# One attention and mixture-of-experts kernel: another order of the work at the end of attention

## The chip, the core and the metric

The kernel runs on one core of a Trainium2 chip. The core has five engines that take their instructions in order and meet through semaphores: TensorE (PE: matmuls and transposes into PSUM banks), VectorE (DVE), ScalarE (ACT), GpSimd (POOL) and SyncE (SP, which only issues DMAs here). The metric is the device time of one execution in microseconds (us).

## The reference

Sixteen sequences of 128 rows by 128 columns go through an attention layer and then through a mixture of experts, and the result is added to the input. Cut to what matters here:

```python
# attention, per batch b: 16 heads of 64, one shared key and value head, one null key
xn = ln(x, g_norm); q = l2norm(xn @ Wq) * q_scale; k = l2norm(xn @ Wk) * k_scale
attn = softmax(8 * q @ k.T + bias, axis=-1)          # 128 x 129 per head
y = ln((attn @ v).reshape(b, n, 1024) @ Wout, g_out)  # 128 x 128 per batch
# experts: one shared, seven routed, each row goes to its best two
logits = y @ wr.T + rb
scores, idx = top_k(softmax(logits), 2); scores = scores / scores.sum(-1)
out = x + expert_shared(y) + sum(w[e] * expert_e(y) for the two chosen e)
```

## The kernel before, in words

Each engine's program is written out by hand; there is no scheduler. Attention is a pipeline over the sixteen batches: `run_steps` calls a function `step(t, ...)` for t = 0 to 18 on each engine (NB = 16), and each stage inside it names how many steps back its batch lies: `scores(c, 1)` works on batch t - 1, `mix(c, 2)` on batch t - 2. A batch has four chunks c of four heads. In step t TensorE multiplies queries, then scores (batch t - 1), turns the normalized exponentials (`turn_p`, batch t - 2), mixes them with the values (`mix`) and projects (`project`, batch t - 3, into y). VectorE adds the bias to the scores and finds the row maxima (`scores`, L1000 and L1004), inverts the sums of exponentials (`invert`, L1012), computes the query norms (`norms`, the reciprocal roots of L798 to L804) and keeps y with its statistics (`keep_y`, L1017 and L1018; `gather_y`, L910, makes mean and variance a step later). ScalarE makes the exponentials (`exp`, L671) and evicts the turned chunks and mixes from PSUM (`keep_pT` L686, `keep_oT` L698). GpSimd multiplies a chunk by its inverted sums (`norm_p`, L491, released by `invert`) and adds the mask to the bias (`add_mask`, L482). The order of the calls in `step` is the order on the engine.

At the end y is normalized and routed, in two parts: the first twelve batches (Y_FIRST = 12, three groups of four) and the last four. For the first part VectorE computes the reciprocal roots of the twelve batches' variances (`root_y(0)`, L915 and L798 to L804) at the end of step 15 (t = NB - 1), scales group 0 (`scale_y`, L920) at the end of step 16 and groups 1 and 2 in step 17. TensorE turns the groups (`turn_y`), ScalarE evicts them (`keep_yT`), and TensorE multiplies them with the router weights (`logits`), group 0 in step 17 and groups 1 and 2 in step 18. The router weights are turned through bank 2, scaled by VectorE (L1046) and then announced (`router_kept`). VectorE then chooses the two best experts (`choose(0)`, L927 to L940), TensorE counts (`count(0)`), VectorE ranks (`rank(0)`) and GpSimd sends the rows to DRAM: 24 indirect DMAs for the first part, 8 for the second (L526), one behind the other. Meanwhile the shared expert runs over the sixteen batches; its tiles come first on TensorE, and the routed tiles start when the last sent row has landed and the first tile is loaded back. What VectorE does for the last four batches (`root_y(1)`, `scale_y(3)`) stands in its program behind `rank(0)` and `share_out(0)`, and the shared tiles wait for it.

A PSUM bank is free for the next writer only after its reader is done: this is what `turned_bank` and `y_bank` arrange. In step 17 the four chunks of p are turned into banks 5, 0, 1, 2 and the groups of y into banks 3, 0, 1; each group of y waited until the p chunk in its bank was evicted.

Of the kernel before, what the change touches and what calls it, by code (L numbers as in the profile page):

```python
# [26 lines left out]
def adaln_ffn_kernel(nc: bass.Bass, x, cond, mask, g_norm, wq, wkv, q_scale, k_scale, null_bias, w0, b0, g0,  # L27
                     w1, b1, g1, w2, b2, wout, g_out, shared_gate, shared_up, shared_down, routed_gate, routed_up, routed_down, router_w, router_bias, out):
    NB, S, D = x.shape
# [45 lines left out]
    with ctx:  # L75
# [209 lines left out]

        y_bank = (3, 0, 1, 2)

# [283 lines left out]
        def _(act):  # L571
# [69 lines left out]
            def keep_yT(g):  # L641
                act.wait_ge(y_turned, g + 1)
                nc.scalar.activation(YT[:, g * 512:(g + 1) * 512], bank[y_bank[g]][:, :], ACT.Copy).then_inc(yT_kept, 1)

            def step(t, p, on):
# [47 lines left out]
                def keep_oT(g, back):  # L693
                    if on(back):
# [4 lines left out]
                                             bank[6][:, :].rearrange("p (k s) -> p k s", k=HALF)[:, :, ::-1], ACT.Copy).then_inc(oT_kept, 1)  # L699

                keep_q(0)
                keep_pT(0)
                square_q(0)
                keep_oT(1, 3)
                exp(3, 2)
                if t == 1:
# [7 lines left out]
                if t == 1:  # L714
                    keep_up(act, LATE[2])
                keep_pT(2)
                if t == NB + 1:
                    keep_yT(0)
                exp(1, 1)
# [10 lines left out]
                if t == 1:  # L730
                    keep_expert(act, LATE[3])
                if t == NB + 1:
                    keep_yT(1)
                    keep_yT(2)

# [49 lines left out]
        def _(dve):  # L785
# [194 lines left out]
            def step(t, p, on):  # L980
# [33 lines left out]
                def keep_y():  # L1014
                    if on(3):
                        dve.wait_ge(y_made, t - 2)
                        nc.vector.tensor_copy(y_sb[:, t - 3, :], bank[7][:, 0:D])  # L1017
                        nc.vector.bn_stats(y_bst[:, t - 3, :], bank[7][:, 0:D]).then_inc(y_kept, 1)  # L1018
                        if t > 3:
                            gather_y(t - 4)  # L1020
# [23 lines left out]
                if t == NB + 1:  # L1044
                    dve.wait_ge(router_turned, 1)
                    nc.vector.tensor_scalar(router_wT[:, 0:NE], bank[2][:, 0:NE], gocol[:, 0:1], None, ALU.mult).then_inc(router_kept, 1)  # L1046
                    scale_y(1)
                    scale_y(2)
                if t == NB + 2:
# [14 lines left out]
                if t < 2:  # L1064
                    low_expert(LATE[2 * t + 1])
                invert(2, 1)
                if t == NB - 1:
                    root_y(0)
                if t == NB:
                    scale_y(0)  # L1070

# [93 lines left out]
        def _(pe):  # L1165
# [89 lines left out]
            def turn_y(g):  # L1255
                pe.wait_ge(y_normed, g + 1)
                pe.wait_ge(biased, NCH * NB)
                pe.wait_ge(p_kept, NCH * (NB - 1) + g + 1)
                for b in range(4 * g, 4 * g + 4):
                    last = turn(bank[y_bank[g]][:, (b % 4) * P:(b % 4 + 1) * P], y_sb[:, b, :])  # L1260
                last.then_inc(y_turned, 1)
# [17 lines left out]
            def step(t, p, on):  # L1279
# [39 lines left out]
                def turn_p(c):  # L1319
                    if on(2):  # L1320
# [6 lines left out]
                        if at == 5:  # L1327
                            need(pe, p_kept, n)
                        if at == 2:
                            pe.wait_ge(router_kept, 1)  # L1330
                        for k in range(HC):
# [55 lines left out]
                if t == NB + 1:  # L1387
                    pe.wait_ge(biased, NCH * NB)
                    turn(bank[2][:, 0:NE], router_sb[:, :]).then_inc(router_turned, 1)
                if t == NB + 2:  # L1390
                    logits(1)
                    logits(2)
                project()
                if t == NB + 1:
                    turn_y(0)
                turn_p(2)
# [15 lines left out]
                turn_pn()  # L1412
                if t == NB + 1:
                    turn_y(1)
                    turn_y(2)
                mix(2, 2)
                if t == NB + 1:
                    logits(0)

# [88 lines left out]
```

## Time and profile before

| what | us |
|---|---|
| median of 3 runs (431.12 to 432.34) | 431.64 |
| the profiled execution | 430.97 |
| its span, first to last instruction | 428.8 |
| PE busy | 352.0 (82%) |
| VectorE busy | 290.7 (68%) |
| ScalarE busy | 280.1 (65%) |
| GpSimd busy | 228.9 (53%) |
| mean granted TensorE clock | 0.940 |

The span has three parts: preparation to about 50, attention to about 268, experts to 413, and the final sums and stores. Step 15 of attention starts on VectorE at 229, step 16 at 246, and the shared tiles start on TensorE at 282. Times in rows are counted from the span's start. A granted clock of 1.00 is 2.4 GHz, 0.50 is 1.2 GHz. A busy share is an average over stages with different limits, so the chain of waits of one stretch says more than the table.

### The profile page before, as it was taken

Reading aid. Unit: us, or ns where it says so; the run is one execution under the profiler, and the core shown is the slowest. Engines: PE = TensorE matmul, PEld = TensorE weight load, DVE = VectorE, ACT = ScalarE, POOL = GpSimd, SP = SyncE. Lnnn points to the kernel's source line nnn. Section 1 sums busy time; section 2 is a strip of 40 time slices with the busy share of each in tenths; the row PEclk is TensorE's granted clock in tenths of the full one; section 3 lists DMA queues with packets and bytes.
Section 4 is the critical chain, followed back from the end, with each engine's and each line's share of the span. In section 5 each row is a group of like instructions: output and inputs, shape, how many; then the busy total and the mean of one; then the engine's idle time right before and its main releaser. Section 6 shows DMA issues by size and latency. Waiting matters only on the chain.

```text
span 428.8 us, 10211 instructions
## 1 busy us (share of the span) xinstructions
PE 352.0 (82%) x2921; PEld 291.0 (68%) x2922; DVE 290.7 (68%) x1144; ACT 280.1 (65%) x935; POOL 228.9 (53%) x253
## 2 busy tenths in 40 slices
PE   0286776999999999999999879177999999899930
PEld 0275655677777777777777548166989999899920
DVE  2839385888888888888888884837545555555614
ACT  1385594999999999999999585063554445444410
POOL 5024843688766677678865342277730444443430
PEclk9998995999999999999999969668999999999985
DMA  7917299990000000000000000011121122112118
GB/s 171 265 35 202 69 213 194 206 159 2 2 2 2 3 2 2 3 0 2 3 2 2 2 0 2 12 50 56 52 56 39 51 61 62 50 49 62 36 25 271
DMA packets 39479, 26.54 MB, mean 62 GB/s; under 512 B 4465, under 2 KB 37131, under 8 KB 39439
## 3 DMA queue, kind: packets, MB, share of 16 engines
q1 hardware_dynamic: 33680, 19.55, 21.0%
q0 software_dynamic: 2240, 4.23, 2.9%
q10 hardware_dynamic: 3518, 2.26, 2.1%
q8 instruction: 20, 0.33, 0.3%
q14 instruction: 21, 0.16, 0.1%
HBM read 12.89 MB, written 13.54 MB: 62 GB/s over the span
## 4 chain that ended last, share of the span: by engine, by line
PE 67%; DVE 11%; POOL 7%; issue 6%; DMA 5%; ACT 3%; ACTq 0%; SPq 0%; POOLq 0%; DVEq 0%
PE bank L1171 51%; PE bank L1168 16%; POOL sent_rows L526 7%; DVE p_space L1000 2%; DMA xnT<-result_rows 2%; DMA q_space<-in_L_cond_g_dram 1%; DVE p_space L827 1%; ACT xn L599 1%; DVE low L1004 1%; ACT p_space L671 1%; DVE GL L904 1%; DMA sent_rows<-p_space,row_index 1%; DVE stat L802 1%; DVE stat L803 1%; DMA result_rows<-oT_space,dest_ring 0%
## 5 line engine op out<-in xcount | busy, mean ns | idle before, releaser
L671 ACT ACTIVATE p_space<-p_space,low 128x129 f32<-128x129 f32 x256 | 99.0, 392 | 5.3 <-DVE low L1004 5.3
L491 POOL TENSOR_TENSOR p_space<-p_space,inv 128x516 f32<-128x516 f32 x64 | 67.0, 1048 | 64.4 <-DVE inv L1012 64.4
L1000 DVE SCALAR_TENSOR_TENSOR p_space<-bank,rn,biasm_space 128x129 f32<-128x129 f32 x256 | 72.0, 343 | 22.9 <-PE bank L1171 22.6
L482 POOL TENSOR_TENSOR biasm_space<-bias,madd 128x516 f32<-128x516 f32 x64 | 75.6, 1193 | 7.2 <-DVE p_space L1000 7.1
L532 POOL DMA_INDIRECT result_rows<-oT_space,dest_ring x38 | 37.4, 983 | 61.2 <-DVE dest_ring L1141 61.2
L758 ACT ACTIVATE biasm_space<-bank 128x384 f32<-128x384 f32 x54 | 26.6, 492 | 54.7 <-PE bank L1168 54.7
L671 ACT ACTIVATION_READ_ACCUMULATOR p_space<-p_space,low 128x1 f32 x256 | 48.6, 190 | 0.0
L1168 PE MATMUL bank<-ident,p_space 128*128 128x128 f32 (+1 forms) x272 | 46.4, 288 | 2.1 <-POOL p_space L491 1.8
L1171 PE MATMUL bank<-DT,biasm_space 128*128 (+1 forms) x324 | 45.8, 278 | 1.3 <-ACT biasm_space L758 1.3
L1004 DVE TENSOR_REDUCE low<-p_space 128x4 f32<-128x516 f32 x64 | 44.2, 691 | 2.2
L1171 PEld LDWEIGHTS bank<-DT,biasm_space 128*128 128x128 f32 x324 | 43.4, 193 | 2.2 <-issue 1.8
L1171 PEld LDWEIGHTS bank<-KB,q_space 64*128 64x128 f32 x512 | 33.4, 192 | 16.4 <-issue 10.8
L1171 PE MATMUL bank<-KB,q_space 64*128 64x129 f32 x512 | 42.7, 297 | 1.8 <-DVE p_space L1000 1.8
L686 ACT ACTIVATE pT<-bank 128x512 f32<-128x512 f32 x64 | 37.4, 584 | 8.6 <-PE bank L1171 8.3
L1171 PE MATMUL bank<-GH,yh 128*128 (+1 forms) x108 | 40.5, 375 | 3.0 <-DVE yl L1112 3.0
L1171 PE MATMUL bank<-pT,V 128*64 128x256 f32 x256 | 42.5, 412 | 0.1
L1168 PEld LDWEIGHTS bank<-ident,p_space 128*128 128x128 f32 (+1 forms) x272 | 29.9, 141 | 11.6 <-POOL p_space L491 4.5
L1171 PE MATMUL bank<-xnT,wq_sb 128*128 128x128 f32 x256 | 36.3, 286 | 1.7 <-ACT sq L662 1.7
L1171 PEld LDWEIGHTS bank<-xnT,wq_sb 128*128 128x128 f32 x256 | 31.9, 196 | 7.4 <-issue 5.2
L1171 PE MATMUL bank<-GH,yl 128*128 (+1 forms) x108 | 35.7, 331 | 0.0
L1171 PE MATMUL bank<-GL,yh 128*128 (+1 forms) x108 | 35.6, 330 | 0.0
L1168 PE MATMUL bank<-ident,biasm_space 128*128 128x128 f32 x179 | 30.3, 284 | 3.7 <-DVE biasm_space L877 3.7
(217 smaller groups left out, 676.6 us busy)
## 6 DMA issues: line engine op xcount, KB each, us to landing
sent_rows<-fill_row SPq DMA_DIRECT2D x2, 1950.0 KB, 24.1
sent_rows<-fill_row SPq DMA_DIRECT2D x2, 1885.0 KB, 19.7
q_space<-sent_rows SPq DMA_DIRECT2D x38, 65.0 KB, 1.8
xs<-in_x_dram SPq DMA_DIRECT2D x4, 256.0 KB, 6.7
bias<-bias_rows SPq DMA_DIRECT2D x1, 1024.0 KB, 5.8
xnT<-result_rows ACTq DMA_DIRECT2D x4, 256.0 KB, 6.2
xn<-result_rows SPq DMA_DIRECT2D x4, 256.0 KB, 5.2
out_dram<-xs SPq DMA_DIRECT2D x4, 256.0 KB, 2.4
```

Source lines behind the costliest of these rows:

```text
L482: nc.gpsimd.tensor_tensor(biasm[:, b % 2, heads, :], bias[:, heads, :], madd[:, b:b + 1, :].to_broadcast([P, HC, KEYS]), ALU.add).then_inc ...
L491: nc.gpsimd.tensor_tensor(v, v, spread(inv[:, b % 2, heads], KEYS), ALU.mult).then_inc(p_normed, 1)
L526: nc.gpsimd.indirect_dma_start(out=sent_dram[:, :], out_offset=bass.IndirectOffsetOnAxis(ap=row_index[:, n, b:b + 1], axis=0), in_=send[k] ...
L532: nc.gpsimd.indirect_dma_start(out=result_dram[:, :], out_offset=bass.IndirectOffsetOnAxis(ap=dest_ring[:, m:m + 1], axis=0), in_=result[: ...
L599: last = nc.scalar.activation(xn[:, b, :], xs[:, b, :], ACT.Identity, bias=ma[:, b:b + 1], scale=ra[:, b:b + 1])
L671: last = nc.scalar.activation(v, v, ACT.Exp, bias=low[:, b % 2, h:h + 1], accum_out=den[:, b % 2, h:h + 1])
L686: nc.scalar.activation(pT[:, c % 2, :], bank[turned_bank(t, c)][:, :], ACT.Copy).then_inc(p_kept, 1)
L758: nc.scalar.activation(hT[:, (m - 3) % 2, :], bank[4 + (m - 3) % 2][0:IC, 0:ICH * P], ACT.Copy).then_inc(hT_kept, 1)
L1000: last = nc.vector.scalar_tensor_tensor(Pb[:, q, h, :], src, rn[:, q, h:h + 1], biasm[:, q, h, :], ALU.mult, ALU.add)
L1004: nc.vector.tensor_reduce(low[:, q, c * HC:(c + 1) * HC], Pb[:, q, c * HC:(c + 1) * HC, :], AX_X, ALU.max, negate=True).then_inc(maxed, 1)
L1168: return nc.tensor.transpose(out, in_, ident[0:n, 0:n])
L1171: return nc.tensor.matmul(out, a, b, start=start, stop=stop, skip_group_check=True)
```

## The change

Seven edits in the orders of three engines; GpSimd's and SyncE's orders and the number of instructions stay the same. VectorE: the gathering of the twelfth batch and `root_y(0)` move from the end of step 15 to the end of step 14, `scale_y(0)` from the end of step 16 to the end of step 15, `scale_y(1)` and `scale_y(2)` from the middle of step 17 to the end of step 16. ScalarE, step 17: the last four exponentials come first, and the three evictions of turned groups stand together ahead of the third chunk's. TensorE, step 17: the three turned groups stand together ahead of the projection, and all logits of the first part directly behind it, ahead of the last turns and mixes. The groups of y lie in banks 3, 1, 2 and 6 instead of 3, 0, 1 and 2, and the waits follow: the third group waits for `router_kept`, and the p chunks that are turned into banks 1 and 2 wait until the y groups there are evicted.

```diff
--- before.py
+++ after.py
@@ -283,7 +283,7 @@
             for t in range(NB + STAGES):
                 step(t, t % 2, lambda k, t=t: 0 <= t - k < NB)
 
-        y_bank = (3, 0, 1, 2)
+        y_bank = (3, 1, 2, 6)
 
         def turned_bank(t, c):
 
@@ -698,11 +698,14 @@
                         nc.scalar.activation(oT[:, b % 2, g * HALF * P:(g + 1) * HALF * P].rearrange("p (k s) -> p k s", k=HALF),
                                              bank[6][:, :].rearrange("p (k s) -> p k s", k=HALF)[:, :, ::-1], ACT.Copy).then_inc(oT_kept, 1)
 
+                if t == NB + 1:
+                    exp(3, 2)
                 keep_q(0)
                 keep_pT(0)
                 square_q(0)
                 keep_oT(1, 3)
-                exp(3, 2)
+                if t != NB + 1:
+                    exp(3, 2)
                 if t == 1:
                     keep_across(act, LATE[1])
                 keep_pT(1)
@@ -713,9 +716,10 @@
                 exp(0, 1)
                 if t == 1:
                     keep_up(act, LATE[2])
+                if t == NB + 1:
+                    for g in range(Y_FIRST // 4):
+                        keep_yT(g)
                 keep_pT(2)
-                if t == NB + 1:
-                    keep_yT(0)
                 exp(1, 1)
                 keep_sums()
                 if t < 2:
@@ -729,9 +733,6 @@
                 exp(2, 1)
                 if t == 1:
                     keep_expert(act, LATE[3])
-                if t == NB + 1:
-                    keep_yT(1)
-                    keep_yT(2)
 
             run_steps(act, step)
 
@@ -1016,7 +1017,7 @@
                         dve.wait_ge(y_made, t - 2)
                         nc.vector.tensor_copy(y_sb[:, t - 3, :], bank[7][:, 0:D])
                         nc.vector.bn_stats(y_bst[:, t - 3, :], bank[7][:, 0:D]).then_inc(y_kept, 1)
-                        if t > 3:
+                        if t > 3 and t - 4 != Y_FIRST - 1:
                             gather_y(t - 4)
 
                 def norms():
@@ -1044,8 +1045,6 @@
                 if t == NB + 1:
                     dve.wait_ge(router_turned, 1)
                     nc.vector.tensor_scalar(router_wT[:, 0:NE], bank[2][:, 0:NE], gocol[:, 0:1], None, ALU.mult).then_inc(router_kept, 1)
-                    scale_y(1)
-                    scale_y(2)
                 if t == NB + 2:
                     choose(0)
                 keep_y()
@@ -1064,10 +1063,14 @@
                 if t < 2:
                     low_expert(LATE[2 * t + 1])
                 invert(2, 1)
+                if t == NB - 2:
+                    gather_y(Y_FIRST - 1)
+                    root_y(0)
                 if t == NB - 1:
-                    root_y(0)
+                    scale_y(0)
                 if t == NB:
-                    scale_y(0)
+                    scale_y(1)
+                    scale_y(2)
 
             run_steps(dve, step)
 
@@ -1255,7 +1258,8 @@
             def turn_y(g):
                 pe.wait_ge(y_normed, g + 1)
                 pe.wait_ge(biased, NCH * NB)
-                pe.wait_ge(p_kept, NCH * (NB - 1) + g + 1)
+                if g == Y_FIRST // 4 - 1:
+                    pe.wait_ge(router_kept, 1)
                 for b in range(4 * g, 4 * g + 4):
                     last = turn(bank[y_bank[g]][:, (b % 4) * P:(b % 4 + 1) * P], y_sb[:, b, :])
                 last.then_inc(y_turned, 1)
@@ -1326,8 +1330,8 @@
                         at = turned_bank(t, c)
                         if at == 5:
                             need(pe, p_kept, n)
-                        if at == 2:
-                            pe.wait_ge(router_kept, 1)
+                        if t == NB + 1 and at in y_bank[0:Y_FIRST // 4]:
+                            pe.wait_ge(yT_kept, y_bank.index(at) + 1)
                         for k in range(HC):
                             last = turn(bank[at][:, k * P:(k + 1) * P], Pb[:, p, c * HC + k, 0:S])
                         last.then_inc(p_turned, 1)
@@ -1387,12 +1391,12 @@
                 if t == NB + 1:
                     pe.wait_ge(biased, NCH * NB)
                     turn(bank[2][:, 0:NE], router_sb[:, :]).then_inc(router_turned, 1)
-                if t == NB + 2:
-                    logits(1)
-                    logits(2)
+                    for g in range(Y_FIRST // 4):
+                        turn_y(g)
                 project()
                 if t == NB + 1:
-                    turn_y(0)
+                    for g in range(Y_FIRST // 4):
+                        logits(g)
                 turn_p(2)
                 mix(0, 2)
                 scores(2, 1)
@@ -1410,12 +1414,7 @@
                 if t == 1:
                     expert_across(LATE[3])
                 turn_pn()
-                if t == NB + 1:
-                    turn_y(1)
-                    turn_y(2)
                 mix(2, 2)
-                if t == NB + 1:
-                    logits(0)
 
             run_steps(pe, step)
```

VectorE, from the last reciprocal of step 14 into the scores of step 15 (`rn` and `biasm_space` are the query norms and the masked bias). Before:

```order
L1012 RECIPROCAL inv<-den 128x4 [waits exped]
L1000 SCALAR_TENSOR_TENSOR p_space<-bank,rn,biasm_space 128x129 [waits p_turned,biasm_first,pn_turned,rnorm_made,scored]
L1000 SCALAR_TENSOR_TENSOR p_space<-bank,rn,biasm_space 128x129 x3
L1004 TENSOR_REDUCE low<-p_space 128x4 [waits biased]
L1000 SCALAR_TENSOR_TENSOR p_space<-bank,rn,biasm_space 128x129 [waits p_turned,pn_turned,biasm_first,scored]
```

The same place in the change (its lines are numbered one higher here):

```order
L1013 RECIPROCAL inv<-den 128x4 [waits exped]
L911 BN_AGGR stat<-stat 128x2 [waits y_kept]
L916 TENSOR_SCALAR stat<-stat 128x12 [waits y_gathered]
L799 TENSOR_TENSOR stat<-stat,ints 128x12 [waits dve_step]
L801 TENSOR_TENSOR stat<-ints,stat 128x12 [waits dve_step]
L803 TENSOR_TENSOR stat<-stat 128x12 [waits dve_step]
L804 SCALAR_TENSOR_TENSOR stat<-stat 128x12 [waits dve_step]
L805 SCALAR_TENSOR_TENSOR stat<-stat 128x12 [waits dve_step]
```

The gathering and the roots now stand between that reciprocal and the scores of step 15; the last three rows come twice more before these.

VectorE, from the last reciprocal of step 16 on (`router_wT` are the kept router weights, `xn` holds y). Before:

```order
L1012 RECIPROCAL inv<-den 128x4 [waits exped]
L920 TENSOR_SCALAR xn<-xn,stat 128x128 x4
L1012 RECIPROCAL inv<-den 128x4 [waits exped]
L1046 TENSOR_SCALAR router_wT<-bank,gocol 128x7 [waits router_turned]
L920 TENSOR_SCALAR xn<-xn,stat 128x128 x8
L1017 COPY xn<-bank 128x128 [waits y_made]
```

The same place in the change:

```order
L1013 RECIPROCAL inv<-den 128x4 [waits exped]
L921 TENSOR_SCALAR xn<-xn,stat 128x128 x8
L1013 RECIPROCAL inv<-den 128x4 [waits exped]
L1047 TENSOR_SCALAR router_wT<-bank,gocol 128x7 [waits router_turned]
L1018 COPY xn<-bank 128x128 [waits y_made]
```

The eight scalings have moved ahead of the last reciprocal and of the router weights; the four of group 0 have left for the end of step 15.

TensorE, step 17, from the turned router weights on (`wo_sb`: projection, `xn`: a group of y turned, `p_space`: a chunk turned, `pT,V`: a mix). Before:

```order
L1168 MATMUL bank2<-ident,router_sb 128x7 [waits biased]
L1171 MATMUL bank7<-wo_sb,oT_space 128x128 [waits rnorm_made,null_kept,y_kept,pn_kept,oT_kept]
L1171 MATMUL bank7<-wo_sb,oT_space 128x128 x7
L1171 MATMUL bank7<-null_out,pnT 128x128
L1168 MATMUL bank3<-ident,xn 128x128 [waits p_kept,biased,y_normed]
L1168 MATMUL bank3<-ident,xn 128x128 x3
L1168 MATMUL bank1<-ident,p_space 128x128 [waits p_normed]
L1168 MATMUL bank1<-ident,p_space 128x128 x3
L1171 MATMUL bank6<-pT,V 64x256 [waits oT_kept,p_kept]
```

The same step in the change, from the third turned group on:

```order
L1171 MATMUL bank2<-ident,xn 128x128 [waits router_kept,biased,y_normed]
L1171 MATMUL bank2<-ident,xn 128x128 x3
L1174 MATMUL bank7<-wo_sb,oT_space 128x128 [waits rnorm_made,null_kept,y_kept,pn_kept,oT_kept]
L1174 MATMUL bank7<-wo_sb,oT_space 128x128 x7
L1174 MATMUL bank7<-null_out,pnT 128x128
L1174 MATMUL bank5<-router_wT,xnT 128x7 [waits yT_kept,router_kept]
L1174 MATMUL bank5<-router_wT,xnT 128x7 x3
```

The projection now stands behind all three turned groups, and the logits (three such pairs of rows) behind it; the next row after them is the third turned chunk, which before came ahead of all logits, as did the first two mixes.

## Rows read from the trace of the kernel before

**Rows 1.** Chain that ended last, steps 16 to sends: start, us, what.

```profile
245.66 1.14 DVE p_space L1000 x4
...
249.43 1.06 POOL p_space L491
...
250.54 1.11 PE bank L1168 x4
...
268.59 1.42 issue
270.01 0.66 PE bank L1171 x4
...
275.44 1.21 POOL sent_rows L526
```

**Rows 2.** Timeline of TensorE, last logits, last projection, first routed tile: start, us, what.

```profile
264.34 1.95 PE L1171 MATMUL bank<-router_wT,xnT 128*128 128x7 f32 x16
266.14 2.03 PE L1171 MATMUL bank<-wo_sb,oT_space 128*128 128x128 f32 x16
...
320.10 0.33 PE L1168 MATMUL bank<-ident,q_space 128*128 128x128 f32 x1 [1.04 <-DMA q_space<-sent_rows]
```

**Rows 3.** Timeline of VectorE, steps 15 and 16.

```profile
229.38 1.13 DVE L1000 SCALAR_TENSOR_TENSOR p_space<-bank,rn,biasm_space 128x129 f32<-128x129 f32 x4
...
237.09 1.13 DVE L1000 SCALAR_TENSOR_TENSOR p_space<-bank,rn,biasm_space 128x129 f32<-128x129 f32 x4 [0.45 <-PE bank L1171]
...
241.32 0.14 DVE L915 TENSOR_SCALAR stat<-stat 128x12 f32<-128x12 f32 x1
241.50 1.06 DVE L798 TENSOR_TENSOR stat<-stat,ints 128x12 int32<-128x12 int32 x1
242.59 1.11 DVE L800 TENSOR_TENSOR stat<-ints,stat 128x12 int32<-128x12 int32 x1
243.74 0.17 DVE L802 TENSOR_TENSOR stat<-stat 128x12 f32<-128x12 f32 x1
...
252.86 1.12 DVE L1000 SCALAR_TENSOR_TENSOR p_space<-bank,rn,biasm_space 128x129 f32<-128x129 f32 x4 [1.16 <-PE bank L1171]
```

**Rows 4.** Timeline of GpSimd beside the ends of steps 14 and 15.

```profile
230.45 1.19 POOL L482 TENSOR_TENSOR biasm_space<-bias,madd 128x516 f32<-128x516 f32 x1
...
241.48 1.05 POOL L491 TENSOR_TENSOR p_space<-p_space,inv 128x516 f32<-128x516 f32 x1 [3.72 <-DVE inv L1012]
242.49 1.19 POOL L482 TENSOR_TENSOR biasm_space<-bias,madd 128x516 f32<-128x516 f32 x1
```

**Rows 5.** Timeline of TensorE, steps 15 and 16, waits in brackets.

```profile
235.74 0.66 PE L1168 MATMUL bank<-ident,p_space 128*128 128x128 f32 x4
236.32 0.72 PE L1171 MATMUL bank<-KB,q_space 64*128 64x129 f32 x8
...
246.94 0.72 PE L1171 MATMUL bank<-KB,q_space 64*128 64x129 f32 x8 [1.75 <-DVE p_space L1000]
...
250.54 1.11 PE L1168 MATMUL bank<-ident,p_space 128*128 128x128 f32 x4 [1.83 <-POOL p_space L491]
251.58 1.23 PE L1171 MATMUL bank<-KB,q_space 64*128 64x129 f32 x8
```

**Rows 6.** Stretch 247 to 248: length, busy PE PEld DVE ACT POOL, granted clock, DMA.

```profile
247.00:248.00 1.00, 1.00 (x10) 0.75 (x12) 1.00 (x4) 0.45 (x3) 0.00 (x0) 0.81 0.00 0
```

**Rows 7.** Timeline of VectorE, scalings of y and router weights.

```profile
255.10 1.81 DVE L920 TENSOR_SCALAR xn<-xn,stat 128x128 f32<-128x128 f32 x4
...
257.80 0.19 DVE L1046 TENSOR_SCALAR router_wT<-bank,gocol 128x7 f32<-128x7 f32 x1
257.91 2.97 DVE L920 TENSOR_SCALAR xn<-xn,stat 128x128 f32<-128x128 f32 x8
...
277.05 1.11 DVE L920 TENSOR_SCALAR xn<-xn,stat 128x128 f32<-128x128 f32 x4
```

**Rows 8.** Timeline of ScalarE, the last eviction of a mix.

```profile
264.45 0.60 ACT L698 ACTIVATE oT_space<-bank 128x512 f32<-128x512 f32 x1 [0.96 <-PE bank L1171]
```

## The prediction

> **What bounds the kernel now.** I read the chain that ended last first, from step 15 of attention to the first routed tile [rows 1]. It runs through VectorE: the roots of the first twelve batches end, the scores of step 16 start at 245.66, GpSimd normalizes a chunk at 249.43, TensorE turns it at 250.54 and from there works without a gap until 268.59. Then it waits 1.42 us for the routing choice, counts at 270.01, and VectorE's ranks release the sends at 275.44. The sends are one serial queue on GpSimd, and the first routed tile, which waits for the last of them, starts at 320.10 after TensorE has stood idle for 1.04 us [rows 2]. So whatever moves the count at 270.01 moves the end by the same amount: turns, scaling and shared tiles of the last four batches stand behind the same ranks on VectorE and move with it. Then I read VectorE in steps 15 and 16 [rows 3], what GpSimd did beside it [rows 4], and TensorE's waits and clock [rows 5, 6]. Step 15 begins at 229.38 with no wait before it, step 16 at 245.66, straight behind the roots. TensorE pays for the roots in step 16: it waits 1.75 and 1.83 us, and afterwards its granted clock falls to 0.5 (0.81 in the mean of 247 to 248), the lower of its levels, 1.2 in place of 2.4 GHz; eight score products then last 1.23 us against 0.72.
>
> **Roots a step ahead (VectorE, step 14).** The row of eleven operations lasts from 241.32 to 245.66, 4.34 us, because two of them stand beside GpSimd operations that start with them and end only with these: 1.06 and 1.11 us, where others of the row take 0.17 [rows 3, 4]. At 229.38 the same pair of GpSimd operations runs, and its second ends at 230.45 + 1.19 = 231.64. The rest of the row takes 245.66 - 243.74 = 1.92, with 0.06 for the hand-over: scores of step 15 start at 233.62, 4.24 later. The gathering of the twelfth batch's statistics, which moves along, costs below 0.1 and saves it later.
>
> TensorE is full in step 15, so nothing there hides this. Queued behind the late scores on VectorE are the reciprocal that releases GpSimd's normalizing (and so the last turn of the step) and the keeping of y that releases the sums of squares. That is what happened in step 16 before, whose last scores came 252.86 - 245.66 = 7.20 after its first [rows 3]. I take the same in step 15 and 0.3 for the sums of squares that now stand ahead of that turn: 233.62 + 7.20 + 0.3 = 241.12. It includes a fall of the clock. The other end, without the fall, is the same without the wait of 1.16 in that row and without the 0.3: 6.04, so 239.66. I take the first, since the waits would be those of step 16. From the last scores to the end of the step's norms 241.32 - 237.09 = 4.23 pass: 245.35.
>
> **First scaling a step ahead (VectorE, end of step 15).** Four scalings took 1.81 with one GpSimd operation beside them and 1.11 with none [rows 7]. At the end of step 15 two GpSimd operations follow each other, as at 241.48 and 242.49 [rows 4]; a second block adds some 0.9 (a blocked start of 1.11 in place of one of about 0.2): 2.7, between 1.11 and 1.81 + 1.11 = 2.9. Before, it was hidden, at the end of step 16 behind TensorE; now scores stand behind it. Step 16 starts at 245.35 + 2.7 = 248.05 and not at 245.66. So the move gains nothing for step 16: the roots have left the end of step 15, and the delay they made a step earlier, less the waits that VectorE had in step 15, plus the scaling, is 2.4 more.
>
> **Step 16.** Before, 255.10 - 245.66 = 9.44 passed to the scaling [rows 1, 7]. I take the clock to be back by then: the turn and the scores last 1.11 and 1.23 at the lower clock, and in step 15, at full clock, 0.66 and 0.72 [rows 5]; 0.96 less, 8.48: 256.53. Other end: no gain.
>
> **Eight scalings ahead of the last reciprocal, groups turned ahead of the projection.** The eight take 2.97 and now stand ahead of the reciprocal and of the kept router weights (0.2) [rows 7]: 259.70. TensorE's third turned group waits for exactly that (a new wait), and behind it in its queue stand the projection of batch 14, all twelve logits and the last turns and mixes. Group, 0.58 [rows 5]; 268.59 - 266.14 = 2.45 for the projection and three times (266.14 - 264.34) / 2 = 0.9 for the logits: 265.43 [rows 1, 2]. They ended at 266.14 before, so logits come 0.7 earlier.
>
> **What the logits are moved past.** Two turns and four mixes, each about as long as a turn's 0.58, two evictions of ScalarE of about 0.5 net (0.60 in its row [rows 8]) that nothing covers any more, and the last projection, 2.45, now stand between logits and count: 3.5 + 1.0 + 2.45 = 6.95. The choice, 270.01 - 266.14 = 3.9 before, lies hidden beside it; the wait of 1.42 is gone. Count at 272.38 against 270.01: **2.4 later**. VectorE keeps the last y beside the count, as long as it did before.
>
> **Edits at nothing.** The last exponentials ahead of two evictions: their reciprocal now stands behind the eight scalings, which end later; that gives nothing unless those are gone. Three evictions of turned groups ahead of one of p: the projection and the logits cover them. Other banks, and one wait dropped: GpSimd's and SP's orders stay as they were.
>
> **The sum** against the profiled execution (430.97, span 428.8): 433.4. The median of the three runs is 0.67 above that execution, so I give 431.64 + 2.4 = **434.0**.
>
> **Rivals.** First, *the clock holds in step 15*. Against it: the waits of 1.75 and 1.83 cost it in step 16; for it: step 15 has queries and sums besides. Scores at 239.66 in place of 241.12: 1.46 less, 0.9 later, 432.6.
>
> Second, *the clock falls in both steps*: 0.96 comes back, 3.3 later, 435.0. In favour: TensorE still waits for GpSimd's chunk in step 16, 249.43 + 1.11 - 245.66 = 4.9 after the step's start. Against: it falls only once in the rows of before. The Trainium skill (TensorE: Matmul & The Clock Gate, HAM oscillation) has it that waits between groups of matmuls cost the clock anew each time; by that rule this rival is the likeliest. The trace shows the fall after one such step and no second.
>
> Third, on the other side, *VectorE doesn't meet GpSimd in the moved work*. The place is the port at the starts of roots and scalings; the price is 0.9 + 0.95 for the roots, 2.7 - 1.11 = 1.6 for the first scaling, and 2.97 - 2 x 1.11 = 0.75 for the others: 4.2 less, 1.8 earlier than before, 429.8. It decides from 2.4 on, so if more than half of the meetings are gone. Against it: the reciprocal that stands just ahead releases GpSimd both times, and its first operation started at 241.48, before VectorE's at 241.50. The Trainium skill (SBUF — State Buffer, SBUF: two separate sides) says that whichever of the two starts first holds the shared port for its whole instruction; by that rule GpSimd wins again, as the operation of gathering gives it another start, and the sum stays.
>
> That the change doesn't do what it says is excluded: the orders above show it.
>
> **How the numbers follow.** Forecast 0.45; both falls 0.17; clock holds 0.18; no meetings 0.13; 0.07 for what I don't see, half of it faster. A measurement of this kernel tells about 0.3% from no change, 1.3 us: slower begins at 432.9, faster at 430.3. Slower: 0.17 + 0.39 of the forecast + 0.03 = 0.59; same: 0.18 + the forecast's lower edge of 0.06 = 0.24; faster 0.17. The range reaches from just inside the third rival, 430.0, past the second, 435.4; the cases that are not faster lie between 432 and 435.4.
>
> **What would show it.** In the trace after: scores of step 15 starting some 4.2 after the last reciprocal of step 14; TensorE idle in step 15 and its clock down there; four scalings of 2.7 at the end of step 15; step 16 starting 2.4 later; TensorE waiting for scalings and router weights ahead of its third turned group; no wait ahead of the count, which stands directly behind the last projection, 2.4 later. Wrong it would be if step 16 started earlier than 245.66, or if logits ended over 2 us earlier than I say.

## The result, and the profile after

The changed kernel takes 436.56 us in the median, from 433.32 to 437.6, beside 431.70 for the kernel before on the same chip: 1.0104 times as long, with an interval of 1.0079 to 1.0128. It is slower, as forecast, but by 4.9 us in place of 2.4, and beyond the range (430.0 to 435.4). The profiled execution took 436.62, with a span of 434.4. Of the 5.65 that this is above the one of before, 0.74 was there ahead of anything that the change touches: GpSimd's mask at the end of step 14 stands at 231.19 in place of 230.45 [rows 4]. The times below are to be read with that in mind.

The page of the kernel after, its span and the granted clock in forty slices:

```profile
span 434.4 us, 10212 instructions
...
PEclk9996995999999999999999787855999999999975
```

VectorE's timeline, from the moved roots to the router weights; it answers to [rows 3, 7]:

```profile
230.21 1.05 DVE L916 TENSOR_SCALAR stat<-stat 128x12 f32<-128x12 f32 x1
231.29 1.11 DVE L799 TENSOR_TENSOR stat<-stat,ints 128x12 int32<-128x12 int32 x1
...
234.56 1.13 DVE L1001 SCALAR_TENSOR_TENSOR p_space<-bank,rn,biasm_space 128x129 f32<-128x129 f32 x4
...
242.08 1.13 DVE L1001 SCALAR_TENSOR_TENSOR p_space<-bank,rn,biasm_space 128x129 f32<-128x129 f32 x4 [1.54 <-PE bank L1174]
...
246.31 2.71 DVE L921 TENSOR_SCALAR xn<-xn,stat 128x128 f32<-128x128 f32 x4
248.94 1.12 DVE L1001 SCALAR_TENSOR_TENSOR p_space<-bank,rn,biasm_space 128x129 f32<-128x129 f32 x4
...
257.32 2.84 DVE L921 TENSOR_SCALAR xn<-xn,stat 128x128 f32<-128x128 f32 x8
...
260.17 0.19 DVE L1047 TENSOR_SCALAR router_wT<-bank,gocol 128x7 f32<-128x7 f32 x1
```

GpSimd's timeline, the operations that start just ahead of them [rows 4]:

```profile
230.18 1.05 POOL L491 TENSOR_TENSOR p_space<-p_space,inv 128x516 f32<-128x516 f32 x1 [2.97 <-DVE inv L1013]
231.19 1.19 POOL L482 TENSOR_TENSOR biasm_space<-bias,madd 128x516 f32<-128x516 f32 x1
...
246.47 1.06 POOL L491 TENSOR_TENSOR p_space<-p_space,inv 128x516 f32<-128x516 f32 x1 [3.93 <-DVE inv L1013]
247.49 1.18 POOL L482 TENSOR_TENSOR biasm_space<-bias,madd 128x516 f32<-128x516 f32 x1
```

TensorE's timeline, the waits of steps 15 and 16, the tail from the third turned group to the count, and the first routed tile [rows 2, 5]:

```profile
235.84 0.72 PE L1174 MATMUL bank<-KB,q_space 64*128 64x129 f32 x8 [1.10 <-DVE p_space L1001]
...
238.74 1.08 PE L1174 MATMUL bank<-sq,hsel 128*32 128x128 f32 x16 [1.61 <-issue]
...
253.81 0.66 PE L1171 MATMUL bank<-ident,p_space 128*128 128x128 f32 x4 [2.10 <-POOL p_space L491]
...
260.50 0.63 PE L1171 MATMUL bank<-ident,xn 128*128 128x128 f32 x4 [0.18 <-DVE router_wT L1047]
...
263.26 3.36 PE L1174 MATMUL bank<-router_wT,xnT 128*128 128x7 f32 x24
266.47 1.09 PE L1171 MATMUL bank<-ident,p_space 128*128 128x128 f32 x4
267.50 1.98 PE L1174 MATMUL bank<-pT,V 128*64 128x256 f32 x8
...
273.21 2.05 PE L1174 MATMUL bank<-wo_sb,oT_space 128*128 128x128 f32 x16 [0.70 <-ACT oT_space L698]
...
275.60 0.68 PE L1174 MATMUL bank<-o_space 128*128 128x84 f32 x4
...
325.55 0.33 PE L1171 MATMUL bank<-ident,q_space 128*128 128x128 f32 x1 [0.85 <-DMA q_space<-sent_rows]
```

Stretches of the kernel after: length, busy time of PE, PEld, VectorE, ScalarE and GpSimd, granted clock, DMA [rows 6]:

```profile
239.00:244.00 5.00, 5.00 (x36) 2.87 (x29) 3.39 (x11) 3.68 (x16) 3.54 (x4) 0.50 0.01 2
...
255.00:258.00 3.00, 3.00 (x16) 1.41 (x13) 2.59 (x8) 3.00 (x15) 2.44 (x3) 0.53 0.00 0
263.00:265.00 2.00, 2.00 (x18) 1.88 (x18) 0.58 (x3) 0.00 (x0) 0.00 (x0) 1.00 0.00 0
265.00:266.00 1.00, 1.00 (x8) 1.00 (x9) 0.00 (x0) 0.00 (x0) 0.00 (x0) 0.71 0.00 0
266.00:272.00 6.00, 6.00 (x27) 3.50 (x28) 3.25 (x14) 1.94 (x4) 0.00 (x0) 0.50 0.01 3
```

Set beside the forecast (third column: the forecast plus 0.74):

| point | forecast | + 0.74 | measured |
|---|---|---|---|
| scores of step 15 | 233.62 | 234.36 | 234.56 |
| last scores of step 15 | 241.12 | 241.86 | 242.08 |
| step 16 | 248.05 | 248.79 | 248.94 |
| eight scalings | 256.53 | 257.27 | 257.32 |
| router weights kept | 259.70 | 260.44 | 260.36 |
| logits ended | 265.43 | 266.17 | 266.47 |
| count | 272.38 | 273.12 | 275.60 |

Down to the logits no point is off by more than 0.3. From there to the count 9.13 pass in place of 6.95. In that stretch the clock is at its lower level although TensorE works without a gap: it falls between 265 and 266, inside the row of 24 matmuls of 7 columns (twelve products of the code, each two matmuls in the trace), and is back soon after 272. A turned chunk takes 1.09 there, and 0.66 at full clock [rows 5]. That is a third fall; the other two stand in step 15, in the wait of 1.61, and in step 16, behind that of 2.10. Everything behind the count moved with it: the last wait ahead of the routed tiles is 0.85 for 1.04 before [rows 2].

### The profile page after: what moved, and what is told of

Same layout as the page of the kernel before. It is cut to its first block, busy times and chain, and to the rows that moved or that the text cites. A ratio compares the mean times of both kernels' runs of the same rounds, so it can differ in the third digit from the quotient of the medians.

```text
span 434.4 us, 10212 instructions
## 1 busy us (share of the span) xinstructions
PE 360.6 (83%) x2921; PEld 297.6 (68%) x2922; DVE 291.4 (67%) x1144; ACT 280.1 (64%) x935; POOL 228.6 (53%) x253
## 4 chain that ended last, share of the span: by engine, by line
PE 64%; DVE 14%; POOL 7%; issue 6%; DMA 4%; ACT 4%; ACTq 0%; SPq 0%; POOLq 0%; DVEq 0%
PE bank L1174 49%; PE bank L1171 15%; POOL sent_rows L526 7%; DVE p_space L1001 2%; ACT p_space L671 2%; DMA xnT<-result_rows 2%; DMA q_space<-in_L_cond_g_dram 1%; DVE xn L921 1%; DVE low L1005 1%; DVE p_space L828 1%; ACT xn L599 1%; DVE GL L905 1%; DVE stat L803 1%; DVE stat L804 1%; DMA sent_rows<-p_space,row_index 1%
## 5 line engine op out<-in xcount | busy, mean ns | idle before, releaser
L1171 PE MATMUL bank<-ident,p_space 128*128 128x128 f32 (+1 forms) x272 | 48.4, 297 | 2.4 <-POOL p_space L491 2.1
L1174 PE MATMUL bank<-pT,V 128*64 128x256 f32 x256 | 44.5, 432 | 0.1
L1171 PEld LDWEIGHTS bank<-ident,p_space 128*128 128x128 f32 (+1 forms) x272 | 31.3, 146 | 12.6 <-issue 4.8
L1171 PE MATMUL bank<-ident,biasm_space 128*128 128x128 f32 x179 | 31.4, 294 | 3.8 <-DVE biasm_space L878 3.8
```

The costliest lines, as they stand in the source:

```text
L1171: return nc.tensor.transpose(out, in_, ident[0:n, 0:n])
L1174: return nc.tensor.matmul(out, a, b, start=start, stop=stop, skip_group_check=True)
```

## The experiments

Theory 1: the row of narrow matmuls that the change puts together makes the clock fall by itself; the rest of the loss is the forecast's. Theory 2: the fall is a late effect of the waits in steps 15 and 16, whatever the logits are. Theory 3: the whole loss comes from VectorE's moves. The kernels were timed in four groups, each beside runs of the kernel before on the same chip; the ratios are against those, and times of different groups are compared by their ratios alone.

**The changed kernel again.**

> The changed kernel once more, on the same chip and beside the same runs of the kernel before as the three others: 1.0104 times the kernel before, so about 436 where that takes 431.7. In its trace the late fall of the clock should stand again in or right behind the row of 24 logits, and its tail from logits to count should take about 9.1 us.

436.47, ratio 1.0080 (1.0051 to 1.0110). The fall came at the same place, and logits and tail took 3.57 and 8.9. Of the fourteen executions in the two comparisons twelve lie from 435.9 to 437.9 and two at 433.3.

**Logits apart.**

```diff
                 if t == NB + 1:
-                    for g in range(Y_FIRST // 4):
-                        logits(g)
+                    logits(0)
                 turn_p(2)
                 mix(0, 2)
+                if t == NB + 1:
+                    logits(1)
                 scores(2, 1)
                 mix(1, 2)
+                if t == NB + 1:
+                    logits(2)
```

> The changed kernel, with its three batches of early logits apart again: the first behind the projection of batch 14, the second behind the first mix, the third behind the second mix of step 17. Theory 1: in the changed kernel the clock falls at 265.7 because 24 matmuls of 7 columns stand in one row without anything wide between them, and this costs the 9.1 - 6.95 = 2.2 us by which its tail is too long. Then here the granted clock stays at full level from the logits to the count, and the time is 2.2 us below the changed kernel's: about 434.4. Theory 2: the fall at 265.7 is a late effect of TensorE's waits in steps 15 and 16 and has nothing to do with the logits. Then it comes here too, at the same place, and the time is that of the changed kernel, 436.6.

434.98, ratio 1.0056 (1.0033 to 1.0078). Its trace has the falls of steps 15 and 16 and none behind the logits. TensorE's timeline:

```profile
263.40 1.06 PE L1174 MATMUL bank<-router_wT,xnT 128*128 128x7 f32 x8
...
267.03 1.06 PE L1174 MATMUL bank<-router_wT,xnT 128*128 128x7 f32 x8
267.95 0.74 PE L1171 MATMUL bank<-ident,p_space 128*128 128x128 f32 x5
268.62 1.30 PE L1174 MATMUL bank<-pT,V 128*64 128x256 f32 x8
...
273.01 0.68 PE L1174 MATMUL bank<-o_space 128*128 128x84 f32 x4
```

The count comes 2.6 earlier than in the changed kernel, with the same work. As theory 1 has it; but the order changed too, so this alone does not name the columns. The traced execution took 433.88; two of the twelve, at 437.3 and 437.7, were as slow as the changed kernel, and no trace shows why.

**The columns alone.**

```diff
-                    last = mm(bank[5][:, b * NE:(b + 1) * NE], YT[:, b * P:(b + 1) * P], router_wT[:, 0:NE], True, True)
+                    wide = 18 if b < Y_FIRST else 1
+                    last = mm(bank[5][:, b * NE:(b + wide) * NE], YT[:, b * P:(b + 1) * P],
+                              router_wT[:, 0:NE].unsqueeze(1).to_broadcast([P, wide, NE]), True, True)
```

> The changed kernel with the same 24 matmuls for the early logits, at the same place and with the same stationary tiles, but 126 columns each in place of 7 (the seven router columns are read eighteen times over; what stands behind the first seven is overwritten by the next batch or never read). The projection's 16 matmuls of 128 columns take 2.03 us, 16 logits 1.95, so the row costs the same 2.9 us. Theory 1 (the narrow columns let the clock fall in the row): the clock stays at 1.00 from the logits to the count, the tail takes about 7 us in place of 9, and the time is 2.2 us below the changed kernel's: 434.2 where that takes 436.4. Theory 2 (the fall comes from the waits before, whatever the logits are): it falls at the same place, 436.4.

434.78, ratio 1.0063 (1.0040 to 1.0086); the slowest of its six runs is 435.24. TensorE's timeline and two stretches:

```profile
264.24 2.94 PE L1174 MATMUL bank<-router_wT,xnT 128*128 128x126 f32 x24
267.02 0.60 PE L1171 MATMUL bank<-ident,p_space 128*128 128x128 f32 x4
...
271.31 2.05 PE L1174 MATMUL bank<-wo_sb,oT_space 128*128 128x128 f32 x16 [0.69 <-ACT oT_space L698]
...
273.70 0.68 PE L1174 MATMUL bank<-o_space 128*128 128x84 f32 x4
```

```profile
266.00:269.00 3.00, 3.00 (x27) 2.30 (x26) 1.58 (x7) 0.69 (x2) 0.00 (x0) 1.00 0.00 0
269.00:272.00 3.00, 2.10 (x17) 1.20 (x16) 1.68 (x8) 2.35 (x5) 0.00 (x0) 1.00 0.02 5
```

The waits ahead are those of the changed kernel, place and number of the logits too; with eighteen times the columns the fall is gone, and from logits to count 6.68 pass, for the forecast's 6.95. GpSimd's mask at the end of step 14 stands at 232.19 here and at 231.19 in the changed kernel; less that, the count at 273.70 comes 2.9 earlier than at 275.60. The ratios point the same way, with intervals that overlap at the edge (1.0040 to 1.0086 against 1.0079 to 1.0128; the repeat's begins at 1.0051). Theory 2 falls.

**Narrow and wide rows where nothing waits.**

```diff
                         need(pe, y_kept, t - 3)
+                        if 6 <= t < 14:
+                            for k in range(24):
+                                mm(bank[7][:, 3 * P:3 * P + 7], oT[:, q, (k % QT) * P:(k % QT + 1) * P], wo_sb[:, k % QT, 0:7], True, True)
```

> The kernel before with eight additional rows of 24 matmuls of 7 columns each, one ahead of the projection in each of the steps 6 to 13, where TensorE works without a gap at full clock. Their results are used by nobody. 16 of the logits took 1.95 us, so a row takes some 2.9 us if the clock holds. Theory 1 (a long row of narrow matmuls makes the clock fall by itself): the granted clock, 1.00 in these steps before, falls to 0.5 in or right behind most of the eight rows, although no wait stands near; the work behind them runs at half speed, so the kernel grows by more than 8 x 2.9 = 23 us, to 460 or above. Theory 2 (only waits make it fall): it stays at 1.00 through all eight rows: 455 or less.

> The counterpart: the same eight rows with the same stationary tiles, 24 matmuls of 128 columns each. 16 such matmuls take 2.03 us in the projection, as much as 16 logits, so a row takes some 3.0 us. Both theories: the clock stays at 1.00 in and behind the rows, about 8 x 3.0 = 24 us more than before, 455. If the clock falls here too, the number of columns is not what matters.

With 7 columns 519.78, with 128 columns 477.61, beside 432.78. A row was twice as long as meant: each product of the code is two matmuls in the trace, so 8 x 48 were added, and 44.8 us for 384 wide ones is 0.117 each, about as in the projection. A stretch of each with rows in it and no wait of TensorE, narrow first (it holds six of the eight falls; the other two come at 263 and 283, with TensorE as busy):

```profile
100.00:262.00 162.00, 162.00 (x1236) 132.41 (x1235) 82.50 (x319) 94.51 (x359) 71.92 (x66) 0.79 0.01 1
```

```profile
100.00:225.00 125.00, 125.00 (x1184) 101.19 (x1183) 77.62 (x297) 88.67 (x342) 69.03 (x63) 1.00 0.01 2
```

The clock fell in each of the eight narrow rows and in none of the wide ones, with TensorE busy 162.00 of 162.00 us. At full clock narrow and wide logits take about as long (2.84 and 2.94 for 24), so the falls, not the matmuls, make 519.78 - 477.61 = 42 us of it.

**Six wide matmuls among the logits.**

```diff
                     last = mm(bank[5][:, b * NE:(b + 1) * NE], YT[:, b * P:(b + 1) * P], router_wT[:, 0:NE], True, True)
+                    if b < Y_FIRST and b % 2 == 1:
+                        turn(bank[4][:, 2 * P:3 * P], ident[:, :])
```

> The changed kernel with six additional turns of 128 columns (of the identity, into a bank's unused part) among its early logits, one behind every second batch. They are pure additional work for TensorE, some 6 x 0.1 us, and their result is used by nobody. Theory 1 (a long row of narrow matmuls makes the clock fall): the wide matmuls keep it up, and the kernel gets faster by the additional work: 2.2 - 0.6 = 1.6 us less, about 435.0. Theory 2 (late effect of the waits before): the clock falls as before and the kernel is 0.6 to 1.2 us slower than the changed one, 437.2 to 437.8.

434.67, ratio 1.0056 (1.0029 to 1.0082): by the ratio faster than the changed kernel despite more work, as theory 1 said, though the intervals overlap. But in the profiled execution the clock did fall, between 264 and 265, and the fall of step 15 was missing, although TensorE's waits there were those of the changed kernel (1.11 and 1.61). So the median speaks for theory 1 and the trace against its mechanism: inconclusive.

**VectorE's part alone, the roots alone, and the roots alone with wide logits.** From the kernel before:

```diff
-                        if t > 3:
+                        if t > 3 and t - 4 != Y_FIRST - 1:
                             gather_y(t - 4)
...
-                if t == NB - 1:
+                if t == NB - 2:
+                    gather_y(Y_FIRST - 1)
                     root_y(0)
```

That is the roots alone; VectorE's part has the moves of `scale_y` besides.

> The kernel before with VectorE's part of the change alone: roots in step 14, first scaling in step 15, the other eight scalings at the end of step 16. TensorE's and ScalarE's orders are those of before. Theory 1 (two causes that add up: the moves on VectorE, and the fall of the clock in the logits): step 16 starts 2.4 later, its clock gives back up to 1.0, and the logits, 8 and 16 matmuls with a mix between as before, keep their clock: 433.1 to 434.1. Theory 3 (the whole loss comes from the moves on VectorE): 436.6.

> The kernel before with the roots in step 14 and nothing else: the first scaling stays at the end of step 16. By the prediction's terms step 16 starts at 245.35 in place of 245.66 (4.24 later in step 15, less VectorE's waits there), its clock may give back 0.96, and the 2.7 of the first scaling is not on the path: 430.4 to 431.4. If the roots themselves are what costs in the changed kernel, 433.5 or more.

> The kernel with the roots alone a step ahead, and its early logits 126 columns wide. Its executions with narrow logits lay in two groups, seven from 429.9 to 431.7 and five from 433.4 to 434.4 with a mean clock of 0.915; the profiled one, of the second kind, showed the fall in the logits and the last projection at 3.76 us. Theory 1: the second group is gone, all executions between 429.5 and 432. If the columns do not matter: two groups as before.

VectorE's part: 435.33, ratio 1.0045 (1.0021 to 1.0069). The roots alone: 431.57, ratio 0.9992 (0.9969 to 1.0015). Theory 3 would have VectorE's part at the changed kernel's 1.0104; it loses under half of that, though its interval overlaps the repeat's. The clearer evidence against theory 3 is the kernel with wide logits, which keeps VectorE's moves and loses less, and the kernel without them further down, which loses more.

VectorE's part does not isolate the scalings. Its executions lie in two groups, four from 431.7 to 433.0 and eight from 434.8 to 436.4, and the profiled one, of the second, has a fall behind the logits too:

```profile
266.59 2.77 PE L1173 MATMUL bank<-router_wT,xnT 128*128 128x7 f32 x16
269.22 3.76 PE L1173 MATMUL bank<-wo_sb,oT_space 128*128 128x128 f32 x16
```

From the first logits to the count it takes 8.61 (265.02 to 273.63), the kernel before 7.24 (262.77 to 270.01). How much of the loss the scalings make by themselves stays open. The roots alone have two groups as well: seven from 429.9 to 431.7 and five from 433.4 to 434.4, the latter with a mean clock of 0.915 to 0.916. So the 0.9992 is a mean of faster and slower executions, beside 432.44 before. The profiled one, with a span of 432.0, is of the second kind; its last logits and last projection on TensorE:

```profile
265.98 2.77 PE L1172 MATMUL bank<-router_wT,xnT 128*128 128x7 f32 x16
268.61 3.76 PE L1172 MATMUL bank<-wo_sb,oT_space 128*128 128x128 f32 x16
```

With wide logits (431.46, ratio 0.9985, 0.9968 to 1.0001) the same rows read

```profile
264.67 2.05 PE L1172 MATMUL bank<-router_wT,xnT 128*128 128x126 f32 x16
266.55 1.95 PE L1172 MATMUL bank<-wo_sb,oT_space 128*128 128x128 f32 x16
```

and all twelve executions lie between 429.4 and 432.1, at clocks of 0.937 to 0.941: the second group is gone. The first routed tiles of the two profiled executions start at 323.70 and 320.32, 3.4 apart, but 1.35 of that stood at the end of step 14 already (GpSimd's mask at 232.57 and 231.22). So a fall at the logits costs about 2.0 in that order. That it comes in some executions of one and the same kernel and not in others is what the two groups suggest; no trace shows the first group.

**All logits in a row, in the kernel before.** `logits(0)` moves from the end of step 17 to the other two in step 18.

> The kernel before with one edit: the first eight logits move behind the last mix of batch 15, so that all 24 stand in one row there too; the same work in the same time. Theory 1: the clock now falls in or behind this row, and the projection behind it takes 3.76 us in place of 2.03, as where only VectorE's part was changed; logits and count come up to 2 us later: 432.4 to 433.7. If the neighbourhood of the logits does not matter: 431.7, with the clock at 1.00 until the count.

432.45, ratio 0.9996 (0.9984 to 1.0009): theory 1's expectation missed. TensorE's timeline shows the row at full clock:

```profile
263.19 2.84 PE L1171 MATMUL bank<-router_wT,xnT 128*128 128x7 f32 x24
265.89 2.03 PE L1171 MATMUL bank<-wo_sb,oT_space 128*128 128x128 f32 x16
```

A row of this length need not bring the fall, and VectorE's part and the roots alone show one with 16 in a row, in the order of the kernel before, whose trace has none. The traced execution here is the fastest of its twelve (430.65), so it does not tell whether others have it. What else decides stays open.

**TensorE's and ScalarE's part alone.** The changed kernel with the places of `root_y` and `scale_y` as before.

> The changed kernel with VectorE's part undone: roots in step 15, first scaling in step 16, the other eight in step 17 as in the kernel before; TensorE's and ScalarE's new orders stay. Theory 1: steps 15 and 16 run as before, but the eight scalings end only at about 260.9, so the third turned group, with the projection and all logits behind it, waits for them until then as in the changed kernel (260.5), and the clock falls in the logits: no better than the changed kernel, 436.0 to 437.2. If the fall does not come: 434.8. Theory 3 (the whole loss comes from the moves on VectorE): 431.7.

437.91, ratio 1.0134 (1.0112 to 1.0155), the slowest of all reordered kernels and far from theory 3's 431.7. TensorE's timeline:

```profile
261.26 1.09 PE L1169 MATMUL bank<-ident,xn 128*128 128x128 f32 x4 [0.37 <-DVE xn L921]
262.14 3.19 PE L1172 MATMUL bank<-wo_sb,oT_space 128*128 128x128 f32 x16
...
265.68 3.06 PE L1172 MATMUL bank<-router_wT,xnT 128*128 128x7 f32 x24
```

Projection and logits wait behind the third group until its scaling is done, as expected. The projection takes 3.19 here and 1.95 in the changed kernel, since the clock falls at 261 too (0.66 in the mean of 261 to 262). The parts do not add up: by the ratios VectorE's moves cost 0.45% with TensorE's old order and save 0.3 to 0.5% with its new one, which waits for the scalings.

**The other way: roots late.** VectorE's roots at the end of step 16 and all scalings in step 17; then the first turned group beside the other two; then the last two mixes ahead of the groups:

```diff
-                if t == NB - 1:
-                    root_y(0)
                 if t == NB:
-                    scale_y(0)
+                    root_y(0)
```

> The kernel before with the roots moved the other way: from the end of step 15 to the end of step 16, where the chain of scores is over, and all twelve scalings behind them in step 17. TensorE's order is that of before. Theory 1 (the roots cost step 16 their whole 4.3 us, and every place ahead of the scores of step 16 or 15 costs that): step 16 starts 4.3 earlier, at 241.4; the waits of 1.75 and 1.83 shrink; the scalings then end near 258 in place of 260.9; the first turned group waits for its scaling and holds up the mixes behind it, so part of the gain is lost: 428 to 430. Theory 3's view (the roots are hidden beside TensorE's waits): no gain, 431.7.

> As the kernel with late roots, and the first turned group, with its eviction, moved behind the last turns to the other two, so that no mix stands behind a scaling. Theory 1: scalings end near 258, logits near 262.5 in place of 266.1, the choice takes 3.9 and the count stands at 266 to 267 in place of 270.0: 427 to 428.5. If the roots are hidden: 431.7.

> The kernel with late roots and late groups, and TensorE's last two mixes ahead of the turned groups in place of behind them, so that logits follow the third group as soon as it is evicted. With late roots the third scaling ended at 259.6 and its group at 260.36; its eviction takes 0.6 and eight logits 1.06, so the logits end at about 262.2 in place of 264.25 and the count stands 2.0 earlier: 426.1. Theory 1's reserve: the 24 logits stand in a row again; if the clock falls there, the projection takes 1.7 longer but lies beside the choice of 3.9, which then hides it: 426 to 427. If the logits are held by something else: 428.1.

> The fastest kernel so far (late roots, last mixes ahead of the turned groups), with wide early logits. There the clock fell at 262.4 in the row, and the projection took 3.57 us in place of 2.03, beside the routing choice. Theory 1: the fall goes; but the choice of 3.9 us behind the logits then sets the count, so only a wait of about 1.4 comes back: 426.4 to 426.9, at most 0.5 less.

430.21 (ratio 0.9943, 0.9929 to 0.9956), 428.07 (0.9884, 0.9869 to 0.9899), 426.91 (0.9873, 0.9853 to 0.9893), and with wide logits 427.19 (0.9893, 0.9872 to 0.9914). All are faster than both kernels. In the second TensorE's waits of 1.75 and 1.83 in step 16 are gone, and with them the fall there: the clock is at 1.00 until behind the count. The third step gave 0.5 by the ratios, whose intervals overlap, and not 2.0; its rows on TensorE:

```profile
259.61 2.90 PE L1167 MATMUL bank<-router_wT,xnT 128*128 128x7 f32 x24
262.37 3.57 PE L1167 MATMUL bank<-wo_sb,oT_space 128*128 128x128 f32 x16
...
266.28 0.68 PE L1167 MATMUL bank<-o_space 128*128 128x84 f32 x4
```

Here the clock falls behind the logits as well, but the projection lies beside the choice, which takes the 3.9 from 262.37 to 266.28 anyhow. So wide logits gain nothing there; at most 0.5 was expected.

## Why the prediction was wrong

- *What bounds the kernel*: right. The whole delay of the count reached the first routed tile (325.55 - 320.10 = 5.45, of the count 5.59).
- *Roots a step ahead*: right. The two blocked operations met GpSimd again (1.05 and 1.11, behind a start at 230.18), step 15 took the waits of step 16, and its clock fell: the first rival, that it holds, did not come. Alone the move changes nothing in the mean (0.9992), over two groups of executions.
- *First scaling a step ahead*: right, 2.71 for 2.7. The third rival (no meetings with GpSimd) is out. The Trainium skill (SBUF — State Buffer, SBUF: two separate sides) has the port go to whichever starts first; the trace agrees, GpSimd began 0.03 ahead of the roots.
- *Step 16*: its length was right, 8.38 for 8.48. But the second rival's mechanism came: the clock fell in both steps. In step 16 it fell only after 255, and what ran at half speed stood beside exponentials and scalings, for which TensorE then had to wait (0.18); so its price of 0.96 did not come. That this second fall, which the sum did not have, cost nothing there was luck. In the rows of before the fall stands between the two waits (0.81 in 247 to 248, the wait of 1.83 ends at 250.54), and not behind both, as the prediction read it. The Trainium skill (TensorE: Matmul & The Clock Gate, HAM oscillation) has waits between groups of matmuls, longer ones than these, cost the clock anew each time; the trace agrees, in the wait of 1.61 and behind that of 2.10. With the six wide matmuls the same waits of step 15 brought no fall.
- *Eight scalings, groups ahead of the projection*: right, 2.84 for 2.97 and a wait of 0.18; the logits ended 0.30 later than forecast, since their last part ran at half clock.
- *What the logits are moved past*: **this step failed.** The work was the right one, two turns, four mixes, two evictions and a projection, but 6.95 priced it at full clock; it took 9.13. The prediction allowed for falls of the clock only behind waits, and from the third turned group to this fall TensorE does not wait. It came inside the row of 24 narrow matmuls that the edit puts there; with wide logits, nothing else changed, it did not come. The stretch then takes 6.68, and the kernel 1.0063 times before, where the forecast was 434.0 / 431.64 = 1.0055; with logits apart it is 1.0056.

So the direction was right, and so was the mechanism up to the logits, but for the second fall; the tail was mis-sized by 2.2. The range had no term for it, which is why the time lies outside.

## What to carry to other kernels

When an edit puts narrow matmuls side by side, price what stands behind them at the lower clock too, and ask whether something hides it: beside the choice it cost nothing in the kernel with late roots and about 2.0 us with the roots alone, ahead of the count 2.2 us over the forecast. Work that stands ahead of a serial chain may cost as much a step earlier; look for the first place behind the chain (the roots late gave 0.6%, and 1.2% with the first turned group late too, where the roots early gave nothing in the mean). Two parts of a change need not add up: try each alone before keeping or dropping either.

## What was not expected of the hardware

TensorE's granted clock fell from 2.4 to 1.2 GHz while the engine was busy without a gap: eight times in eight rows of 48 matmuls of 7 columns, never in the same rows with 128 columns. In the profile both look alike, 100% busy, and at full clock both take about as long: 24 logits of 7 columns 2.84, of 126 columns 2.94. The Trainium skill (TensorE: Matmul & The Clock Gate, Part 1: The HAM clock gate) has the clock follow how busy the engine has been; here the busy share of the profile was 100% at either level, so that share does not tell it. Why one row of 24 brings a fall and another does not, and why a kernel's executions differ, was not settled.
